# Changes of order in an adaptive-norm transformer block: statistics ahead of a reciprocal, a key product ahead of transposes of y, a root ahead of a square, transposes of x ahead of other work

**Profiler page.** One profiled execution on the slowest core, in us unless ns is written; L12 is line 12 of the kernel. 1 busy time (PEld: TensorE's weight loads), 2 busy tenths in 40 slices (PEclk: granted clock), 3 DMA queues, 4 the chain that ended last, 5 costly groups with the idle time before them and its releaser, 6 DMA issues.

```text
span 344.9 us, 5888 instructions
## 1 busy us (share of the span) xinstructions
PE 338.6 (98%) x1944; PEld 290.9 (84%) x1944; DVE 222.0 (64%) x389; ACT 220.3 (64%) x560; POOL 147.0 (43%) x139
## 2 busy tenths in 40 slices
PE   8999999999999999999999999999999999999995
PEld 7788888888888888888888888889888888888884
DVE  6757757563555665455566455586685888579795
ACT  2773565657576656756664775676589635876592
POOL 2461329736634973654496464477541100000000
PEclk9999999999999999999999999999999999999999
DMA  6953003100300310030030003010000000000011
GB/s 213 353 171 124 2 0 122 63 1 3 122 0 0 122 61 0 0 122 0 1 121 0 0 0 122 2 61 1 3 0 2 0 2 0 0 2 1 1 62 61
DMA packets 12338, 16.53 MB, mean 48 GB/s; under 512 B 720, under 2 KB 8992, under 8 KB 12320
## 3 DMA queue, kind: packets, MB, share of 16 engines
q1 hardware_dynamic: 12048, 16.12, 14.0%
q10 hardware_dynamic: 272, 0.18, 0.2%
HBM read 15.25 MB, written 1.05 MB: 47 GB/s over the span
## 4 chain that ended last, share of the span: by engine, by line
PE 71%; issue 20%; DVE 5%; ACT 2%; POOL 1%; POOLq 0%; ACTq 0%; DVEq 0%
PE bank L1271 15%; PE bank L1273 15%; PE bank L1272 14%; PE bank L1365 8%; PE bank L1348 7%; PE bank L1354 4%; PE bank L1486 2%; PE bank L1501 1%; ACT prob L585 1%; PE bank L1314 1%; DVE yT L1006 1%; PE bank L1318 1%; PE bank L1319 1%; DVE stats L836 1%; DVE hid_lo L921 1%
## 5 line engine op out<-in xcount | busy, mean ns | idle before, releaser
L585 ACT ACTIVATE prob<-bank,negmax 128x128 f32<-128x128 f32 x128 | 45.5, 366 | 23.9 <-DVE negmax L1042 23.9
L391 POOL TENSOR_TENSOR prob<-prob,rinv 128x512 f32<-128x512 f32 x32 | 36.3, 1134 | 56.5 <-DVE rinv L1055 56.1
L1365 PEld LDWEIGHTS bank<-probT,vals 128*128 128x128 f32 x256 | 33.3, 191 | 3.1 <-issue 0.8
L980 DVE SCALAR_TENSOR_TENSOR o_lo<-bank,bias,o_hi 128x512 fp32r<-128x512 f32 x32 | 23.8, 744 | 16.6 <-ACT o_hi L538 16.6
L538 ACT ACTIVATE o_hi<-bank,bias 128x512 fp32r<-128x512 f32 x32 | 22.0, 686 | 18.8 <-PE bank L1365 18.8
L1365 PE MATMUL bank<-probT,vals 128*128 128x128 f32 x256 | 33.9, 275 | 0.0
L488 POOL TENSOR_TENSOR xr<-raw_qk,xt 128x256 f32<-128x256 f32 x1 | 0.7, 723 | 65.9 <-ACT raw_qk L818 65.9
L350 POOL TENSOR_TENSOR wqk_lo<-raw_qk,wqk_hi 128x512 fp32r<-128x512 f32 x15 | 19.4, 1292 | 18.4 <-ACT wqk_hi L493 18.4
L585 ACT ACTIVATION_READ_ACCUMULATOR prob<-bank,negmax 128x1 f32 x128 | 26.1, 204 | 0.0
L1271 PE MATMUL bank<-wv_hi,x_hi 128*128 128x512 f32 x62 | 25.9, 418 | 0.0
L1055 DVE RECIPROCAL rinv<-rowsum 128x4 f32<-128x4 f32 x32 | 5.7, 177 | 31.2 <-ACT prob L585 31.2
(11 more groups left out here) (227 smaller groups left out, 973.0 us busy)
## 6 DMA issues: line engine op xcount, KB each, us to landing
raw_qk<-in_L_cond_qkv_w_dram SPq DMA_DIRECT2D x6, 512.0 KB, 4.6
raw_v<-in_L_cond_qkv_w_dram SPq DMA_DIRECT2D x4, 512.0 KB, 4.5
raw_o<-in_L_cond_out_w_dram SPq DMA_DIRECT2D x4, 512.0 KB, 3.5
t_w<-in_L_cond_ada_w_dram SPq DMA_DIRECT2D x1, 1024.0 KB, 9.6
raw_w<-in_L_cond_ffn_w_dram SPq DMA_DIRECT2D x2, 512.0 KB, 7.1
t_raw<-in_L_ffn_W_fc_dram SPq DMA_DIRECT2D x4, 256.0 KB, 3.8
t_raw<-in_L_ffn_W_proj_dram SPq DMA_DIRECT2D x4, 256.0 KB, 4.0
raw_qk<-in_L_cond_ffn_w_dram SPq DMA_DIRECT2D x1, 1024.0 KB, 4.8
```

Of the source, the lines that this page charges most:

```text
L391: nc.gpsimd.tensor_tensor(e, e, rinv[:, j % 2, :].unsqueeze(2).broadcast_to([P, SQ, P]), ALU.mult).then_inc(norm_done, 1)
L585: e = nc.scalar.activation(prob[:, j % 2, s, :], bank[BS][:, s * P:(s + 1) * P], ACT.Exp, bias=negmax[:, j % 2, s:s + 1], accum_out=rowsum ...
L980: nc.vector.scalar_tensor_tensor(out=lo[:, :], in0=bank[BO][:, :], scalar=bias[:, bass.ds(HG * G + VB + j % HG, 1)], in1=hi[:, :].bitcast( ...
L1365: m = nc.tensor.matmul(bank[BO][:, s * P:(s + 1) * P], vals[:, b, h], probT[:, s, :], start=True, stop=True)
```

**Starting point.**

- median of 3 runs: 346.74 us (346.39 to 347.19)
- the profiled execution's own time: 346.74 us
- its span in the trace: 344.9 us
- TensorE busy (matmul): 338.6 us, 98%
- VectorE busy: 222.0 us, 64%
- ScalarE busy: 220.3 us, 64%
- GpSimd busy: 147.0 us, 43%
- granted TensorE clock, mean: 1.0 of full speed

**Task.**

```python
shift1, scale1, gate1, shift2, scale2, gate2 = split(cond @ ada_w + ada_b, 6)
x1 = ln(x) * (1 + scale1) + shift1
q, k, v = heads(x1 @ qkv_w + qkv_b)               # 16 heads of 128
attn = softmax(q @ k.T * 128 ** -0.5) @ v
y = x + gate1 * (attn @ out_w + out_b)
x2 = ln(y) * (1 + scale2) + shift2
y = y + gate2 * (gelu(x2 @ ffn_w1 + ffn_b1) @ ffn_w2 + ffn_b2)
h = square(relu(y @ ternary(W_fc).T))             # 1024 hidden
out = x + (h * rsqrt(mean(h * h) + eps)) @ ternary(W_proj).T
```

**Change tried.**

1. In the pair units one matmul of the second half of the output product is issued ahead of the fourth pair product, the other two stay behind it.
2. In unit 6 of the last group the key product comes ahead of the transposes of y, and on VectorE the statistics of y come ahead of the reciprocal.
3. At the start, the transposes of the first two sequences of x are issued ahead of the ada product (with four fewer warming matmuls, as each `keep_awake` call issues two per count), the other two after it.
4. The second quad's transposes of x go between the two halves of the third value product; ScalarE modulates ahead of keeping that value block.
5. ScalarE takes the root of quad 0 ahead of a square; VectorE does two final outputs after its last low part and not in the loop.

```diff
@@ ScalarE
-                    act.wait_ge(xt0_done, KD - k)
+                    act.wait_ge(xt0_done, 2 * KD - k)
...
+            modulate(1, SHIFT1, SCALE1, bank[6:8])
             keep_v(2, 3, V_FIRST[2])
-            modulate(1, SHIFT1, SCALE1, bank[6:8])
             keep_v(3, 4, V_FIRST[3])
...
                 ternary_hi(1, c)
-                ternary_square(1, c)
                 if c == 1:
                     square_root(0)
+                ternary_square(1, c)
@@ VectorE
                 if last and j == UG - 1:
                     normalise(2)
+                if last and j == UG - 2:
+                    dve.wait_ge(gt_mm, 1)
+                    stats_of(2)
                 dve.wait_ge(exp_done, i + 1)
                 nc.vector.reciprocal(rinv[:, j % 2, :], rowsum[:, j % 2, :]).then_inc(rinv_done, 1)
...
-                if last and j == UG - 2:
-                    dve.wait_ge(gt_mm, 1)
-                    stats_of(2)
...
-                if c == 5:
-                    finish(2)
-                    finish(3)
             add_squares(1, NC - 1)
             ternary_r_lo(1, NC - 1)
+            finish(2)
+            finish(3)
             row_scale(1)
@@ TensorE
-            def qk_products(a, G, quad, banks=(BQ, BK), between=None):
+            def qk_products(a, G, quad, banks=(BQ, BK), last=False):
                 pe.wait_ge(wqk_l, HG * G + a + 1)
                 project(bank[banks[0]], 0, a, quad).then_inc(q_mm, 1)
-                if between:
-                    between()
+                if last:
                     pe.wait_ge(p_done, UG * G + UG - 2)
                 project(bank[banks[1]], 1, a, quad).then_inc(k_mm, 1)
...
                 out_half(*before(G, j, 2), 0)
+                out_half(*before(G, j, 2), 1, (0,))
                 pair_p4(g, a)
-                out_half(*before(G, j, 2), 1)
+                out_half(*before(G, j, 2), 1, (1, 2))
                 pair_p3(g, a)
...
-                    qk_products(HG - 1, G, 1, (BQ, BV), between=extra)
+                    qk_products(HG - 1, G, 1, (BQ, BV), last=True)
+                    extra()
...
-            keep_awake(7)
+            keep_awake(5)
+            transpose_first((0, 1), 1)
+            transpose_first((0, 1), 0)
             pe.wait_ge(small_cp, 2)
             pe.wait_ge(ada1_in, 16)
             ada_product(0, GATE1, ada_w1, bank[5])
-            transpose_x(0, bank[0:2])
+            transpose_first((2, 3), 1)
+            transpose_first((2, 3), 0)
...
-            v_block(0, 2, V_FIRST[2])
+            third_value(0)
             transpose_x(1, bank[6:8])
+            third_value(1).then_inc(v_mm, 1)
```

More of the change, by code:

```diff
@@ L846, in normalise @@
                 if e == 1:
-                    dve.wait_ge(xt0_done, SQ // 2)
+                    dve.wait_ge(xt0_done, 2 * KD)
                 if e > 1:
@@ L1366, in pv, with out_half @@
                 m.then_inc(pv_mm, 1)
-            def out_half(G, j, c):
+            def out_half(G, j, c, parts=(0, 1, 2)):
                 a, quad = j % HG, j // HG
@@ L1375, in out_half @@
                 hi, lo = head_output(j)
-                m = split_mm(bank[BY + c][:, :], [(wo_hi[:, a, c * P:(c + 1) * P], wo_lo[:, a, c * P:(c + 1) * P],
-                                                   hi[:, :], lo[:, :])], start=a == 0, stop=a == HG - 1)
-                if c == KD - 1:
+                w = slice(c * P, (c + 1) * P)
+                pairs = (wo_hi[:, a, w], hi), (wo_hi[:, a, w], lo), (wo_lo[:, a, w], hi)
+                for n in parts:
+                    m = nc.tensor.matmul(bank[BY + c][:, :], pairs[n][0], pairs[n][1][:, :], start=a == 0 and n == 0,
+                                         stop=a == HG - 1 and n == 2, skip_group_check=True)
+                if c == KD - 1 and 2 in parts:
                     m.then_inc(out_mm, 1)
@@ L1505, in transpose_x @@
             def transpose_x(e, dst):
[L1506 to L1517, removed]
+                src = xn2 if e >= NQ else xn1
                 pe.wait_ge(xn_done, e + 1)
@@ L1522, in transpose_x @@
                 m.then_inc(xt_done, 1)
-            keep_awake(7)
+            def transpose_first(seqs, k):
+                dst = bank[6:8] if seqs[0] else (bank[BV], bank[BO])
+                for s in seqs:
+                    if s < SQ - 1:
+                        pe.wait_ge(xn0_done, s + 1)
+                    else:
+                        pe.wait_ge(xn_done, 1)
+                    m = nc.tensor.transpose(dst[k][:, s * P:(s + 1) * P], xn[:, s, k * P:(k + 1) * P], ident[:, :])
+                m.then_inc(xt0_done, 1)
+            keep_awake(5)
+            transpose_first((0, 1), 1)
+            transpose_first((0, 1), 0)
             pe.wait_ge(small_cp, 2)
```

**Outcome.** Run time stayed within half a per cent, down by 0.43%.

| | before | after |
|---|---|---|
| median | 346.74 us (9 runs) | 345.49 us (9 runs, 344.94 to 345.75) |
| ratio | | 0.9957, 95% interval 0.994 to 0.9975 |
| profiled execution's own time | 346.74 us | 345.75 us |
| its span | 344.9 us | 343.9 us |
| TensorE busy (matmul) | 338.6 us | 338.1 us |

What follows compares the result with a forecast made beforehand. TensorE, busy for 98% of the span, sets the time. Loop 0.7, start 0.2, third value product 0.27 and tail 0.6 us, less 0.15 us in the last group, sum to 1.6 us: 345.2 us, range 344.5 to 346.1.

Steps and rivals of the forecast that it cites:

- the five terms: The whole kernel: 0.7 + 0.2 + 0.27 - 0.15 + 0.6 = 1.6 us, 0.5%.
- The tail: VectorE, without a gap from about 330 us, holds TensorE; moving two final outputs, 0.87 us, brings 0.6 us to the end.
- The earlier root: Before the tail: it removes a weight load's 0.5 us wait, but that gain lies before VectorE's wait and is swallowed.
- The third value product: Near 25.04 us: second x transposes come 0.69 us earlier (three matmuls) and cover TensorE's idle 0.27 us.
- The loop: Twelve pair units: one output matmul of 0.23 us hides a 0.07 us stall ahead of each fourth product; 0.7 us net.
- less what the later copy of kT takes back: Loop: deduction from 12 x 0.07 us for ScalarE's later kT copy, leaving 0.7 us.
- The start: Program start: ScalarE's first modulation, at 9.75 us, needs fewer transposes after the ada product; gain 0.2 us.
- two transposes after the ada product, not four: Start: what ScalarE's first modulation at 9.75 us needs after the change; 0.2 us.
- The last group: Key product fills a 0.2 us hole, but GpSimd's root begins about 0.2 us later and transposes wait; cost 0.15 us.

**Why the prediction came out near, and which steps failed.**

I had forecast 345.2 us (the five terms add up to 1.62 us, which from 346.74 us gives 345.1), and it is 345.49 us; but that near only in sum, with some luck: the largest term, 0.7 us, gave about 0.1 us, and one that was half too small made up for part of it.

**The main cause of the gain is two shortened chains of other engines that TensorE waited for.** Moving two final outputs of VectorE (0.87 us) out of the tail's chain, alone, shortens the tail from 19.20 to 18.52 us, 0.68 us, the same as the whole change. Putting the transposes of x between the halves of the third value product, alone, shortens that stretch from 18.63 to 18.09 us, 0.54 us, again the same as the whole change. Together these are 1.22 us in the traces, beside 1.25 us between the medians of the whole. The medians of the two kernels that have one of the moves each are 0.42 and 0.47 us shorter than before (intervals 0.07 to 0.76 and 0.24 to 0.97 us), which agrees with the traces but is less sharp.

- *The tail, forecast 0.6 us: right.* VectorE had no gap there and TensorE waited for it; the outputs went to a place where VectorE had been waiting for the root. The earlier root was forecast to be swallowed, and was: the tail is as short without it.
- *The third value product, forecast 0.27 us: right mechanism, and the size half of what was measured.* The transposes of x, issued three matmuls earlier, were to cover the idle time at 25.04 us, and they do. For its price I took the idle time in TensorE's row. That time is counted from the modelled end of the last matmul, which lies behind the point where the next could have started. From start to start the stall cost 0.44 us, and the eight small matmuls behind it took another 0.09 us more than they do without a stall. The Trainium skill (Perfetto Trace Analysis, "Summary: the profiler window per engine type") has TensorE's shown window end at an estimated end. The traces without the stall agree: there the row of the transposes ends at 24.52 us (the move alone) and 24.98 us (the whole change), behind the start of the next operation at 24.35 and 24.82 us.
- *The loop, forecast 0.7 us: the step that failed is "less what the later copy of kT takes back".* The forecast was that one output matmul ahead of the fourth pair product hides a stall of 0.07 us in each of twelve units. I named the cost and gave it 0.14 us of the 0.84 us. Putting one output matmul ahead of the fourth product wins about 0.09 us a unit, but the fourth product then ends later in its unit, ScalarE's copy of kT with it, and the scores' load, which starts about 0.23 us after that copy, was already only just in time. It now comes 0.28 us behind the start of the matmul ahead of it and not 0.03 to 0.06 us, and TensorE loses 0.15 us around the scores, at eight of the twelve units. With that move alone in all twelve units the loop's stretch is 0.12 to 0.17 us shorter; with it only in the three units whose kT is not needed in the next unit it is 0.15 to 0.20 us shorter. The stall moved from the fourth product to the scores.
- *The start, forecast 0.2 us: not seen in the time, and not excluded by it.* The start alone gives a ratio of 0.9999 (0.999 to 1.0008), and without it the rest gives 0.9959 against 0.9957. The step "two transposes after the ada product, not four" did what it said: from the end of the ada product's weight loads to ScalarE's first modulation it takes 0.47 us in the changed kernel, and 0.68 or 0.69 us in all six traces with the old start (in the one trace of the start changed alone, an execution whose first 16 us ran at half the pace, 0.72 us). What the sum left out is the time ahead of it. The ada product's loads began at 7.31 us; with the old start they began anywhere from 6.69 to 7.32 us, and took 1.86 to 2.38 us, by when TensorE's pace went up. Four transposes in the place of four warming matmuls do not start the ada product earlier, and whether they start it later could not be told from single executions.
- *The last group, forecast a cost of 0.15 us: not shown.* The key product was to fill a hole of 0.2 us, and the statistics to delay GpSimd's inverse root by as much. From unit 6 to the relu it takes 79.09 us with the change and 79.07 us without its start part, against 79.01 to 79.06 us in kernels that leave it alone: a difference of 0.04 us, no more than the distance varies by itself. The key product filled the hole (the scores of unit 7 come 7.49 us after those of unit 6 and not 7.63 us), but GpSimd's normalising moved back, from 6.52 to 7.16 us after those scores, and its root, which I had put 0.2 us later, began 8.29 us after them and not 8.25 us. The transposes of the next stage, which wait for it, started 11.64 us after them and not 11.60 us; as TensorE got there sooner, its wait grew from 0.20 to 0.30 us. This was read from the traces and has no run of its own.

The measured terms are 0.54 + 0.10 - 0.08 + 0.68 = 1.24 us by the two traces, apart from the start. The forecast of 1.6 us was too high since the loop's term, its largest, was counted almost whole.

**What to carry to other kernels.**

A stall removed by moving work of TensorE forward pushes back whatever is behind it. Before counting the gain, follow the product that is pushed back to its copy and the copy to its next reader, and see whether that reader could have started earlier than it did: here it could not, and 0.15 us lost there outweighed the 0.09 us won. A reader whose row shows no wait can still be just in time. Price a stall from start to start of the matmuls around it and not from the idle time that the row shows. When an engine has a full stretch and then a wait, move what nobody needs yet from the one into the other: that gave 0.68 us here, more than any other part.

**What the runs showed of the hardware.**

The pace of TensorE's first matmuls changes at a moment that differs widely between executions of the same start. The weight loads of the fourteen warming matmuls and the sixteen of the ada product, first in the kernel in which only VectorE's two final outputs were moved, then in that in which only one output matmul went ahead of the fourth product in three units, both with the old start:

```profile
4.37 3.06 PEld L1485 LDWEIGHTS bank<-ident 128*128 128x128 f32 x14
...
7.31 2.34 PEld L1500 LDWEIGHTS bank<-condT,hbuf 128*128 128x128 f32 x16
```

```profile
4.37 2.01 PEld L1491 LDWEIGHTS bank<-ident 128*128 128x128 f32 x14
...
6.69 1.86 PEld L1506 LDWEIGHTS bank<-condT,hbuf 128*128 128x128 f32 x16 [0.31 <-issue]
```

In the first the slow pace, 0.22 us a load, holds through all warming matmuls and into the ada product; in the second most of them already ran at the fast pace, 0.11 us. The second scores start at 23.84 and 22.77 us: 1.07 us of difference that no code makes, as the two programs are the same up to there, and more than any single part of the change gave. With only the order at the start changed (four of the warming matmuls replaced by transposes), one execution stayed at the slow pace to about 15.8 us and took 3.5 us more than the median of its kernel. Whether the new start makes this likelier, or the wait of 0.24 us for a DMA that this execution had ahead of its warming matmuls, is open: it was one of 12 executions there and none of the 9 of the full change, and none of the 48 executions of the kernel before that ran beside the experiments went above 347.44 us.

The granted clock in the rows doesn't show it. The windows of that slow execution (us; busy of TensorE, its loads, VectorE, ScalarE, GpSimd; granted clock; share and GB/s of the DMA):

```profile
7.60:10.80 3.20, 3.20 (x18) 3.20 (x16) 0.10 (x1) 0.63 (x1) 1.26 (x1) 1.00 0.97 319
...
16.80:18.50 1.70, 1.70 (x9) 1.39 (x9) 0.42 (x1) 1.04 (x4) 0.87 (x1) 1.00 1.11 351
```

Both say 1.00, the upper level of 2.4 GHz, though in the first the loads come every 0.22 us. The Trainium skill (TensorE: Matmul & The Clock Gate, "What's actually happening") has the array at 1.2 GHz until it has been busy, and 2.4 GHz then, with the moment of change varying from run to run; the two paces of 0.22 and 0.11 us a load agree with that factor of two. That the slow pace is this clock is not shown here, since the granted clock reads 1.00 at either pace.
